# A graph layer and a mixture of experts on one core: the first stretch reordered, two comparisons moved to GpSimd

## The chip, the cores and the metric

The kernel runs on one core of a Trainium2 chip. Its engines are TensorE (PE in the profile), VectorE (DVE), ScalarE (ACT), GpSimd (POOL) and SyncE (SP), which only issues DMAs here. The metric is the device time of one execution in microseconds; less is better. Before the change the median of three runs is 647.42 us (647.40 to 647.75).

## The reference

Two layers with residuals. In the first, 1250 tokens of 768 features exchange messages over 20000 edges, sorted by destination; in the second, each token passes through the best 2 of 32 experts of four matrices each. The change touches only the first.

```python
x = x + gnn(_layernorm(x), W_fc, attn_l, attn_r, W_res, src, dst)
x = x + ffn(_layernorm(x), gate_w, W1, b1, W2, b2, W3, b3, Wl, bl)

# gnn: 12 heads of 64
ft = einsum('nhd,ed->nhe', h.reshape(n, 12, 64), W_fc)
a1 = einsum('nhd,hd->nh', ft, attn_l)
a2 = einsum('nhd,hd->nh', ft, attn_r)
e = leaky_relu(a1[src] + a2[dst], 0.2)
ee = exp(e - segment_max(e, dst)[dst])
alpha = ee / segment_sum(ee, dst)[dst]
agg = segment_sum(alpha[:, :, None] * ft[src], dst)
return relu(einsum('nhd,ed->nhe', h, W_res) + agg)
```

## The kernel before

Tokens are held in NT = 10 tiles of 128, edges in NE = 157 tiles of 128. Each engine has its own program, written out by hand in the order in which it runs; semaphores join them.

**First stretch, to the first gather.** SP loads x by tiles (L393), between tile 0 and tile 1 the edge lists, and at the end of its list sends the destinations modulo 128 through DRAM (L408, L409) and reads them back broadcast to all partitions, in four parts `OC` of 40, 40, 40 and 37 edge tiles, into `ohT` (L413). ScalarE issues fifteen DMAs for small weights (L1199 to L1208), then waits for VectorE. For each token tile VectorE runs `norm1`: two statistics (L653), their aggregate (L656), an addition (L657); ScalarE takes the root (L1212); VectorE inverts it (L659) and writes the normed tile into one of two buffers `ht` (L660). TensorE transposes that (`turn1`, L1417) into the two banks `duo`, ScalarE copies it to `hT` (L1217), TensorE multiplies it by `bdx` (L1448), which holds W_fc per pair of heads with the attention columns, and ScalarE writes the rows to `ftx` and `a2x` (L1225, L1228). SP stores each finished tile of rows to `edge_rows` in DRAM (L419).

GpSimd sets constants, then takes the first destination of each of 14 groups of edge tiles and subtracts it from the group's (L514, L518, tile `dd`). VectorE turns each part of `ohT` in place into a one-hot by comparing it with the partition's number (`compare`, L673). It takes part 0 behind the norm of tile 8 and the others behind the norm of tile 9, with the maxima of `dd` and a chain of small operations on the groups' first destinations between them.

Behind the last rows VectorE takes maxima and minima (L743, L744), TensorE turns them (L1453), VectorE tests them, sets a flag (L761) that says whether the usual path fits the data, and after a matmul that spreads the largest score writes the last quarter of `a2s` (L765).

**Edges.** GpSimd waits for the flag, `si`, `a2s` and all stored rows, and then gathers one edge tile after the other (L532) into a ring of 16 slots. TensorE multiplies one-hots of destinations with `sel` (L1473) for 10 edge tiles at a time; the first SPRE = 8 such sums go ahead of the edge matmuls, the others go between. VectorE and ScalarE read them (L826, L1268). In batches of four VectorE prepares scores (L784), ScalarE takes the exponential, VectorE multiplies the gathered rows (L796), TensorE adds them up by destination (L1490), VectorE adds groups into `agg` (L808).

**Later work.** Normalisation by the sums (L542 on GpSimd), the second layer norm (L929 to L950), the choice of experts (with `one_hots`, L562, on GpSimd) and 32 experts in turn.

Of the kernel before, what the change touches and what calls it, by code (L numbers as in the profile page):

```python
# [67 lines left out]
def gnn_moe_kernel(nc, x, src, dst, W_fc, attn_l, attn_r, W_res, gate_w,  # L68
# [29 lines left out]
    with ExitStack() as ctx:  # L98
# [66 lines left out]
        def bias_bank(t, i):  # L165
# [94 lines left out]
        limit = sb("limit", [1, 3])  # L260
        over = sb("over", [1, 3])
        over1 = sb("over1", [1, 1])
# [3 lines left out]
        mv = sb("mv", [P, 2])  # L266
        ve = sb("ve", [P, 1])
        sd = sb("sd", [P, 1])
        rstd = sb("rstd", [P, 1])
# [26 lines left out]
        (const_ready, const2_ready, pool_chain, dve_chain, edges_zeroed, edges_in, gnnw_zeroed, gnnw_in,  # L296
         small_in, edges_float, dmr_ready, dm_out, edges_turned, first_spread, first_taken, si_ready, ndm_ready,
         bd_turned, bd_ready, bda_done, bda_ready, var1_ready, sd1_ready, h_ready, h_turned, hT_ready,
         ft_done, ft_ready, h_out, oht_ready, red_ready, red_turned, top_ready, top_spread, flag2_ready,
# [10 lines left out]
             "const_ready const2_ready pool_chain dve_chain edges_zeroed edges_in gnnw_zeroed gnnw_in "  # L310
             "small_in edges_float dmr_ready dm_out edges_turned first_spread first_taken si_ready ndm_ready "
             "bd_turned bd_ready bda_done bda_ready var1_ready sd1_ready h_ready h_turned hT_ready "
             "ft_done ft_ready h_out oht_ready red_ready red_turned top_ready top_spread flag2_ready "
# [27 lines left out]
        SPRE = 8  # L341
        SBATCH = len(AB) - SPRE
        ZB = SBATCH + 2

        def sums_with(b):

            return range(SPRE + b, SPRE + b + 1) if b < SBATCH else ()

# [40 lines left out]

        @block.sync  # L390
        def _(sp):
# [3 lines left out]
            load_x(0)  # L395
            sp.wait_ge(edges_zeroed, 2)
# [6 lines left out]
            for t in range(1, NT):  # L403
                load_x(t)
# [5 lines left out]
                .then_inc(dm_out, 16)  # L410
            sp.wait_ge(dm_out, 32)
# [60 lines left out]
        def _(pool):  # L472
            g = nc.gpsimd
            ch = Chain(pool, pool_chain)

            g.memset(at[:, :, :, :], 0.0).then_inc(gnnw_zeroed, 1)
# [14 lines left out]
            ch.link(g.memset(eps[:, :], LN_EPS))  # L491
            ch.link(g.memset(limit[0:1, 0:1], MAX_RANGE))
            ch.link(g.memset(limit[0:1, 1:2], P - 0.5))
            ch.link(g.memset(limit[0:1, 2:3], 0.5))
# [25 lines left out]

            token_bound = pool.to_reg(NP - 1)
# [3 lines left out]
            with pool.If(pool.value_load(flags[0:1, 1:2]) < 1):  # L525
                pool.wait_ge(si_ready, 1)
                pool.wait_ge(a2s_ready, 1)
# [8 lines left out]
            with pool.Else():  # L536
                g.iota(iota_n, pattern=[[1, NP]], base=0, channel_multiplier=0,
                       allow_small_or_imprecise_dtypes=True).then_inc(wide_iota, 1)
                pool.wait_ge(wide_step, WEND)
# [106 lines left out]
        def _(dve):  # L646
# [4 lines left out]
            def norm(t, xin, hout, var_ready, sd_ready, done):  # L651
                for i in range(2):
                    link(v.bn_stats(bns[:, i, :], xin[:, i * F // 2:(i + 1) * F // 2]))  # L653

                dve.wait_ge(done, t)
                link(v.bn_aggr(mv[:, :], bns[:, :, :]))  # L656
                v.tensor_scalar(ve[:, :], mv[:, 1:2], LN_EPS, None, ALU.add).then_inc(var_ready, 1)  # L657
                dve.wait_ge(sd_ready, t + 1)
                link(v.reciprocal(rstd[:, :], sd[:, :]))  # L659
                v.tensor_scalar(hout, xin if len(hout.shape) == 2 else xin.rearrange("p (q c) -> p q c", c=C6),  # L660
                                mv[:, 0:1], rstd[:, 0:1], ALU.subtract, ALU.mult).then_inc(done, 1)

            def norm1(t):
                dve.wait_ge(x_in[t], 16 if t < NT - 1 else 32)
                if t >= 2:

                    dve.wait_ge(h_turned, t - 1)
                norm(t, base[:, t], ht[t % 2], var1_ready, sd1_ready, h_ready)

            def compare(k):  # L670
# [4 lines left out]

            norm1(0)
# [5 lines left out]
            v.tensor_copy(dmr[:, :, :], edges[:, 1:4:2, :]).then_inc(dmr_ready, 1)  # L682
            norm1(1)
            dve.wait_ge(edges_turned, 1)
# [3 lines left out]

            dve.wait_ge(bd_turned, 1)
            v.tensor_copy(bd0[:, :, :], banks[0][:, 0:P].rearrange("p (b e) -> p b e", b=2)).then_inc(bd_ready, 1)  # L690
            v.tensor_copy(bd1[:, :], banks[0][:, P:2 * P]).then_inc(bd_ready, 1)
            dve.wait_ge(bd_ready, 2)
            v.tensor_copy(bdx[:, :, 0:2 * D1].rearrange("p c (b e) -> p c b e", b=2)[:, :, :, 1:D1],
                          bd0[:, :, :].unsqueeze(1).broadcast_to([P, C6, 2, D])).then_inc(bda_ready, 1)
            dve.wait_ge(bda_done, 1)
            bda = banks[2][:, 0:4 * C6].rearrange("p (c k b) -> p c k b", c=C6, k=2)
            v.tensor_copy(bdx[:, :, 0:2 * D1:D1], bda[:, :, 0, :]).then_inc(bda_ready, 1)
            v.tensor_copy(bdx[:, :, 2 * D1:2 * DX], bda[:, :, 1, :]).then_inc(bda_ready, 1)

# [4 lines left out]
            norm1(2)  # L704
# [10 lines left out]
            for t in range(3, NT):  # L715
                norm1(t)
                if t == NT - 2:
                    dve.wait_ge(const_ready, 1)
                    compare(0)

            compare(1)
            dve.wait_ge(dd_ready, NG)
            v.tensor_reduce(red[:, 2:3], dd[:, :], AX.X, ALU.max).then_inc(red_ready, 1)
            v.tensor_reduce(red[:, 3:4], dd[:, :], AX.X, ALU.min).then_inc(red_ready, 1)
# [8 lines left out]
            compare(2)  # L733

# [457 lines left out]
        def _(act):  # L1192
# [39 lines left out]
            for t in range(NT):  # L1232
# [3 lines left out]
                if t >= 1:  # L1236
                    rows_out(t - 1)
# [532 lines left out]
```

## Time and profile before

| | us |
|---|---|
| median of three runs | 647.42 |
| the profiled execution | 645.89 |
| its span | 644.1 |
| PE busy | 564.9 (88%) |
| DVE busy | 380.1 (59%) |
| POOL busy | 282.7 (44%) |
| ACT busy | 226.5 (35%) |

The page gives busy time by engine, the span in 40 slices, the DMA queues, the chain of work that ended last and the costliest groups of instructions. An engine's share over the whole span says little about the first stretch, where the engines take turns; that is read from the chain in order of time and from the engines' own timelines. A group's mean duration includes what an instruction waits for once it has started, such as a port; its least duration doesn't. GpSimd's spans are rough.

### The profile page before, as it was taken

What the parts mean: (1) busy time and instruction counts of PE and PEld (TensorE: products, weight loads), DVE (VectorE), ACT (ScalarE), POOL (GpSimd) and SP (SyncE); (2) the same over time, 40 slices, a digit from 0 to 9 for tenths busy, and PEclk for the clock granted to TensorE, in tenths of its full rate; (3) what the DMA queues carried; (4) which work ended last, traced back from release to release, by engine and by line L of the source; (5) the groups of instructions that cost most, each with busy time, mean ns of one, the idle gap of its engine ahead of it and who ended that gap; (6) DMA issues with size and microseconds to landing.
All of it is one profiled execution on the core that took longest, in us unless ns stands there. A gap on an engine that the chain in (4) does not pass through costs nothing.

```text
span 644.1 us, 9921 instructions
## 1 busy us (share of the span) xinstructions
PE 564.9 (88%) x3125; PEld 421.6 (65%) x3125; DVE 380.1 (59%) x819; ACT 226.5 (35%) x588; POOL 282.7 (44%) x371
## 2 busy tenths in 40 slices
PE   0883799999999999977884999999999999999780
PEld 0872455555555555557774988888888888888430
DVE  3787789699889899979966122222222222222297
ACT  1463344844333333305532333333333333333100
POOL 2303777777776777229434233333333333331100
PEclk9995699999999999997965999999999999999955
DMA  8864988999988899422256399999999999994198
GB/s 246 302 267 144 311 310 313 351 396 315 312 310 290 305 312 310 168 88 117 98 184 206 99 312 342 344 321 319 337 320 333 307 340 333 316 328 164 43 360 355
DMA packets 58968, 175.97 MB, mean 273 GB/s; under 512 B 10303, under 2 KB 27095, under 8 KB 58419
## 3 DMA queue, kind: packets, MB, share of 16 engines
q1 hardware_dynamic: 38995, 95.90, 42.4%
q0 software_dynamic: 17680, 79.05, 34.4%
q10 hardware_dynamic: 2256, 0.56, 0.5%
q8 instruction: 18, 0.29, 0.2%
q14 instruction: 19, 0.16, 0.1%
HBM read 160.84 MB, written 24.45 MB: 288 GB/s over the span
## 4 chain that ended last, share of the span: by engine, by line
PE 72%; DVE 13%; issue 5%; DMA 4%; POOL 2%; ACT 2%; ACTq 1%; DVEq 0%; POOLq 0%; SPq 0%
PE bank L1490 28%; PE bank L1671 14%; PE bank L1638 13%; PE bank L1645 9%; PE duo L1417 4%; DMA ring<-edge_rows,si 2%; DVE xs L1181 2%; POOL ring L532 2%; DVE ring L950 2%; DVE aggw L929 1%; PE bank L1592 1%; DVE bns L653 1%; DVE ring L796 1%; DVE xs L1069 1%; DVE aggw L673 1%
## 5 line engine op out<-in xcount | busy, mean ns | idle before, releaser
L1490 PE MATMUL bank<-ring,ohr 128*128 128x390 f32 x628 | 210.7, 497 | 4.1 <-DVE ring L796 3.9
L532 POOL DMA_INDIRECT ring<-edge_rows,si x157 | 157.2, 1001 | 80.1 <-PE bank L1490 34.7
L1490 PEld LDWEIGHTS bank<-ring,ohr 128*128 128x128 f32 x628 | 119.8, 192 | 90.3 <-issue 7.6
L796 DVE TENSOR_TENSOR ring<-ring,duo 128x780 f32<-128x780 f32 x157 | 147.7, 964 | 1.2 <-ACT duo L1258 1.2
L595 POOL DMA_INDIRECT y<-ring,so x32 | 32.6, 1017 | 157.7 <-DVE ring L1090 150.2
L1083 DVE TENSOR_SCALAR ring<-bank,bT 128x128 f32<-128x128 f32 x64 | 22.2, 351 | 109.4 <-PE bank L1645 107.0
L1417 PE MATMUL duo<-ident,ring 128*128 128x128 f32 x312 | 48.8, 298 | 18.8 <-DVE ring L950 9.2
L1090 DVE TENSOR_SCALAR ring<-bank,slot_v 128x384 f32<-128x384 f32 x32 | 19.8, 618 | 74.9 <-PE bank L1671 74.9
L1417 PEld LDWEIGHTS duo<-ident,ring 128*128 128x128 f32 x312 | 39.4, 155 | 22.0 <-DVE ring L950 11.3
L1247 ACT ACTIVATE ohr<-iota_p,ndm 128x128 f32<-128x128 f16 x157 | 49.7, 387 | 6.7 <-DVE flags L761 6.7
L1638 PE MATMUL bank<-ring,aggw 128*128 128x128 f32 x384 | 46.4, 278 | 0.0
L1671 PE MATMUL bank<-aggw,ring 128*128 128x384 f32 x128 | 45.4, 498 | 0.5 <-DVE ring L1083 0.4
L1349 ACT ACTIVATE ring<-bank,bT 128x128 f32<-128x128 f32 x64 | 23.5, 367 | 62.9 <-PE bank L1638 62.9
L1638 PEld LDWEIGHTS bank<-ring,aggw 128*128 128x128 f32 x384 | 45.0, 195 | 0.0
L1258 ACT ACTIVATE duo<-z 128x48 f32<-128x48 f32 (+1 forms) x40 | 8.5, 212 | 94.9 <-DVE z L791 94.9
L587 POOL DMA_INDIRECT ring<-h,gi x28 | 29.6, 1058 | 22.3 <-POOL gi L584 22.3
L1358 ACT ACTIVATE ring<-bank,bT 128x128 f32<-128x128 f32 x64 | 23.5, 367 | 37.6 <-PE bank L1645 35.1
L1645 PEld LDWEIGHTS bank<-ring,aggw 128*128 128x128 f32 x256 | 32.3, 192 | 4.6 <-ACT ring L1358 0.6
L1645 PE MATMUL bank<-ring,aggw 128*128 128x128 f32 x256 | 34.0, 276 | 0.5 <-ACT ring L1358 0.5
L1671 PEld LDWEIGHTS bank<-aggw,ring 128*128 128x128 f32 x128 | 23.0, 190 | 15.2 <-DVE ring L1083 0.9
L808 DVE SCALAR_TENSOR_TENSOR aggw<-bank,m,aggw 128x390 f32 x56 | 31.0, 621 | 1.3 <-PE bank L1490 1.3
L1367 ACT ACTIVATE ring<-bank,slot_v 128x384 f32<-128x384 f32 x32 | 18.6, 580 | 37.6 <-PE bank L1671 37.6
(221 smaller groups left out, 752.2 us busy)
## 6 DMA issues: line engine op xcount, KB each, us to landing
aggw<-in_L_ffn_W SPq DMA_DIRECT2D x16, 768.0 KB, 4.6
aggw<-in_L_ffn_Wl SPq DMA_DIRECT2D x16, 768.0 KB, 9.7
aggw<-in_L_ffn_W SPq DMA_DIRECT2D x32, 256.0 KB, 6.0
ring<-y SPq DMA_DIRECT2D x9, 768.0 KB, 6.4
ring<-in_L_ffn_W SPq DMA_DIRECT2D x8, 768.0 KB, 4.8
ring<-in_L_ffn_Wl SPq DMA_DIRECT2D x8, 768.0 KB, 10.0
hres<-in_L_ffn_W SPq DMA_DIRECT2D x8, 768.0 KB, 4.8
hres<-in_L_ffn_Wl SPq DMA_DIRECT2D x8, 768.0 KB, 10.3
```

Of the source, the lines that this page charges most:

```text
L532: g.indirect_dma_start(ring[:, j % SLOTS * FX:(j % SLOTS + 1) * FX], None, h_dram, bass.IndirectOffsetOnAxis(si[:, j:j + 1], 0), bounds_ch ...
L587: g.indirect_dma_start(xg[b], None, h2_dram, bass.IndirectOffsetOnAxis(gi[b][:, 0:1], 0), bounds_check=token_bound, oob_is_err=False).then ...
L595: g.indirect_dma_start(y_dram, bass.IndirectOffsetOnAxis(so[b][:, 0:1], 0), ys[b], None, bounds_check=row_bound, oob_is_err=False).then_in ...
L796: v.tensor_tensor(G[:, k, :, 1:DX], G[:, k, :, 1:DX], w.unsqueeze(2).broadcast_to([P, H, D1]), ALU.mult).then_inc(mult_done, 1)
L808: v.scalar_tensor_tensor(a, pair(g, i), m[:, g:g + 1], a, ALU.mult, ALU.add)\
L1247: a.activation(ohr[:, j % SLOTS, :], iota_p[:, :], ACT.Abs, bias=ndm[:, j:j + 1])\
L1349: a.activation(hid[0][b][:, m, :], banks[m][:, 0:P], ACT.Gelu, bias=at_col(bT[:, 0, m, :], e)).then_inc(g1_ready, 1)
L1417: ins = T.transpose(duo[:, c // 3, P * (c % 3):P * (c % 3) + P], tile(c), ident[:, :])
L1490: ins = T.matmul(pair(g, i), ohr[:, j % SLOTS, :], G[:, j % SLOTS, i * HH:(i + 1) * HH, 1:DX], start=(j == GROUPS[g]), stop=(j == GROUPS[g ...
L1638: ins = T.matmul(banks[m][:, 0:P], part(w1s[s][:, c, :], m), xgT[b][:, c, :], start=(c == 0), stop=(c == C6 - 1))
L1645: ins = T.matmul(banks[2 + m][:, 0:P], part(w[:, c, :], m), xin[:, c, :], start=(c == 0), stop=(c == HC - 1))
L1671: ins = T.matmul(banks[4 + i][:, 0:F // 2], hid[2][b][:, c, :], wls[s][:, c, i * F // 2:(i + 1) * F // 2], start=(c == 0), stop=(c == HC - 1))
```

## The change

- ScalarE first loads the table of the root, by a root of a constant that nobody reads (`unread`), then issues only W_fc and `attn_l`. At the end of the stretch it does the same for the exponential. It also takes over three copies out of bank 1 (`gateT`, `bT`, `bd1`).
- SP loads tile 1 of x and `attn_r` ahead of the edge lists. The other small weights are issued between the store and the broadcast read of the destinations.
- VectorE's `norm1` is cut in two: `stats(t + 1)` is run ahead of `norm1(t)`, with two columns for mean, variance and root. All parts of the attention matrix are made before the edge lists are taken up. The range test on `dd` is done before the last rows are there; both others only test the scores.
- The largest and smallest score are spread and turned in one step, by two matmuls whose stationary operand is a broadcast column; VectorE reduces the product on all partitions and sets the flag before `a2s` is complete.
- GpSimd's gathers wait for the flag, `si` and the stored rows, no longer for `a2s`.
- Parts 2 and 3 of `ohT` are compared by GpSimd, behind its work on `dd` and ahead of its wait for the flag, under a semaphore of their own (`oht_made`); VectorE compares part 0 and part 1 behind the norm of tile 9.
- The first eight sums use four banks in turn instead of two, and TensorE waits for parts 2 and 3 only where a sum needs them.

```diff
+        def sum_bank(k):
+
+            return banks[(0, 1, 4, 5)[k % 4] if k < SPRE else k % 2]
...
             load_x(0)
+            load_x(1)
+            sp.wait_ge(gnnw_zeroed, 2)
+            load_attn(sp, 1, attn_r)
...
+            for b in range(2):
+                sp.dma_start(bdn[D * b:D * b + D, 1, D * b:D * b + D], W_res).then_inc(small_in, 16)
+            sp.dma_start(gate_n[:, :], gate_w).then_inc(small_in, 16)
+            for k, w in enumerate((b1, b2, b3)):
+                sp.dma_start(bn[:, k, :], w).then_inc(small_in, 16)
+            for r in range(3):
+                sp.dma_start(bln[r * NX:(r + 1) * NX, :], bl).then_inc(small_in, 16)
             sp.wait_ge(dm_out, 32)
             for k, (lo, hi) in enumerate(OC):
                 sp.dma_start(ohT[:, lo:hi, :].rearrange("p t e -> p (t e)"),
...
+            for k in range(2, 4):
+                lo, hi = OC[k]
+                pool.wait_ge(oht_in[k], 16)
+                g.tensor_scalar(ohT[:, lo:hi, :], ohT[:, lo:hi, :], iota_c[:, 0:1], None, ALU.is_equal)\
+                    .then_inc(oht_made, 1)
+
...
             pool.wait_ge(flag2_ready, 1)
             with pool.If(pool.value_load(flags[0:1, 1:2]) < 1):
                 pool.wait_ge(si_ready, 1)
-                pool.wait_ge(a2s_ready, 1)
...
-            def norm(t, xin, hout, var_ready, sd_ready, done):
+            def stats(t):
+                dve.wait_ge(x_in[t], 16 if t < NT - 1 else 32)
                 for i in range(2):
-                    link(v.bn_stats(bns[:, i, :], xin[:, i * F // 2:(i + 1) * F // 2]))
-
-                dve.wait_ge(done, t)
-                link(v.bn_aggr(mv[:, :], bns[:, :, :]))
-                v.tensor_scalar(ve[:, :], mv[:, 1:2], LN_EPS, None, ALU.add).then_inc(var_ready, 1)
-                dve.wait_ge(sd_ready, t + 1)
-                link(v.reciprocal(rstd[:, :], sd[:, :]))
-                v.tensor_scalar(hout, xin if len(hout.shape) == 2 else xin.rearrange("p (q c) -> p q c", c=C6),
-                                mv[:, 0:1], rstd[:, 0:1], ALU.subtract, ALU.mult).then_inc(done, 1)
+                    link(v.bn_stats(bns[:, i, :], base[:, t, i * F // 2:(i + 1) * F // 2]))
+                if t >= 2:
+
+                    dve.wait_ge(h_ready, t - 1)
+                link(v.bn_aggr(mv[:, t % 2, :], bns[:, :, :]))
+                v.tensor_scalar(ve[:, t % 2:t % 2 + 1], mv[:, t % 2, 1:2], LN_EPS, None, ALU.add).then_inc(var1_ready, 1)
 
             def norm1(t):
-                dve.wait_ge(x_in[t], 16 if t < NT - 1 else 32)
+                dve.wait_ge(sd1_ready, t + 1)
+                link(v.reciprocal(rstd[:, t % 2:t % 2 + 1], sd[:, t % 2:t % 2 + 1]))
                 if t >= 2:
 
                     dve.wait_ge(h_turned, t - 1)
-                norm(t, base[:, t], ht[t % 2], var1_ready, sd1_ready, h_ready)
+                v.tensor_scalar(ht[t % 2], base[:, t], mv[:, t % 2, 0:1], rstd[:, t % 2:t % 2 + 1], ALU.subtract, ALU.mult)\
+                    .then_inc(h_ready, 1)
...
+            stats(0)
+            stats(1)
             norm1(0)
...
+            stats(3)
+            norm1(2)
...
-            for t in range(3, NT):
+            for t in range(4, NT):
+                if t + 1 < NT:
+                    stats(t + 1)
                 norm1(t)
-                if t == NT - 2:
-                    dve.wait_ge(const_ready, 1)
-                    compare(0)
-
-            compare(1)
-            dve.wait_ge(dd_ready, NG)
-            v.tensor_reduce(red[:, 2:3], dd[:, :], AX.X, ALU.max).then_inc(red_ready, 1)
-            v.tensor_reduce(red[:, 3:4], dd[:, :], AX.X, ALU.min).then_inc(red_ready, 1)
+                if t == 6:
+                    dve.wait_ge(dd_ready, NG)
+                    v.tensor_reduce(red[:, 2:3], dd[:, :], AX.X, ALU.max).then_inc(red_ready, 1)
+                    v.tensor_reduce(red[:, 3:4], dd[:, :], AX.X, ALU.min).then_inc(red_ready, 1)
+
+            dve.wait_ge(const_ready, 1)
+            compare(0)
             link(v.tensor_copy(first_i[:, :], first[:, :]))
             link(v.tensor_single_scalar(first_t[:, :], first_i[:, :], 7, ALU.logical_shift_right))
             link(v.tensor_copy(first_tf[:, :], first_t[:, :]))
...
-            compare(2)
-
-            dve.wait_ge(small_turned, 1)
-            v.tensor_copy(gateT[:, :, :], banks[1][:, 0:C6 * NX].rearrange("p (c n) -> p c n", c=C6))\
-                .then_inc(smallT_ready, 1)
-            v.tensor_copy(bT[:, :, :, :].rearrange("p k c n -> p (k c n)"),
-                          banks[1][:, C6 * NX:C6 * NX + 3 * HC * NX]).then_inc(smallT_ready, 1)
-            compare(3)
+            dve.wait_ge(red_turned, 1)
+            for i, op in enumerate((ALU.max, ALU.min)):
+                ins = v.tensor_reduce(r4[0:1, i:i + 1], banks[0][0:1, i * P:(i + 1) * P], AX.X, op)
+            link(ins)
+            v.tensor_scalar(over[0:1, 0:1], r4[0:1, 0:1], P - 0.5, None, ALU.is_gt)
+            link(v.tensor_scalar(over[0:1, 1:2], r4[0:1, 1:2], -0.5, None, ALU.is_lt))
+            link(v.tensor_tensor(over[0:1, 2:3], over[0:1, 0:1], over[0:1, 1:2], ALU.max))
+            compare(1)
 
             dve.wait_ge(ft_ready, 4 * NT)
...
-            dve.wait_ge(red_turned, 1)
-            for i, op in enumerate((ALU.max, ALU.min, ALU.max, ALU.min)):
-                ins = v.tensor_reduce(r4[0:1, i:i + 1], banks[0][0:1, i * P:(i + 1) * P], AX.X, op)
-            link(ins)
-            dve.sem_inc(top_ready, 1)
-            v.tensor_tensor(over[0:1, 0:1], r4[0:1, 0:1], r4[0:1, 1:2], ALU.subtract)
-            v.tensor_copy(over[0:1, 1:2], r4[0:1, 2:3])
-            link(v.tensor_scalar(over[0:1, 2:3], r4[0:1, 3:4], -1.0, None, ALU.mult))
-            link(v.tensor_tensor(over[0:1, :], over[0:1, :], limit[0:1, :], ALU.is_gt))
-            link(v.tensor_reduce(over1[0:1, :], over[0:1, :], AX.X, ALU.max))
-            v.tensor_copy(flags[0:1, 1:2], over1[0:1, :]).then_inc(flag2_ready, 1)
             dve.wait_ge(top_spread, 1)
-            link(v.tensor_copy(a_top[:, :], banks[1][:, 0:1]))
+            v.tensor_reduce(a_top[:, :], duo[:, 0, 0:P], AX.X, ALU.max)
+            link(v.tensor_reduce(r4[0:1, 2:3], duo[0:1, 0, P:2 * P], AX.X, ALU.min))
+            link(v.tensor_tensor(r4[0:1, 3:4], a_top[0:1, :], r4[0:1, 2:3], ALU.subtract))
+            v.tensor_scalar(flags[0:1, 1:2], r4[0:1, 3:4], MAX_RANGE, over[0:1, 2:3], ALU.is_gt, ALU.max)\
+                .then_inc(flag2_ready, 1)
             link(v.tensor_scalar(m_all[:, :, :], a2, a_top[:, 0:1], None, ALU.add))
             v.scalar_tensor_tensor(a2s[:, :, 3 * H:4 * H], m_all[:, :, :], SLOPE, m_all[:, :, :], ALU.mult, ALU.max)\
...
+            act.wait_ge(eps_ready, 1)
+            a.activation(unread[:, 0:1], eps[:, :], ACT.Sqrt)
...
+            for b in range(2):
+                act.dma_start(bdn[D * b:D * b + D, 0, D * b:D * b + D], W_fc).then_inc(gnnw_in, 16)
+            load_attn(act, 0, attn_l)
+
+            def deviation(t):
+                act.wait_ge(var1_ready, t + 1)
+                a.activation(sd[:, t % 2:t % 2 + 1], ve[:, t % 2:t % 2 + 1], ACT.Sqrt).then_inc(sd1_ready, 1)
...
-            deviation(0, var1_ready, sd1_ready)
+            deviation(0)
+            deviation(1)
             for t in range(NT):
-                if t + 1 < NT:
-                    deviation(t + 1, var1_ready, sd1_ready)
                 turned(t)
+                if t + 2 < NT:
+                    deviation(t + 2)
                 if t >= 1:
                     rows_out(t - 1)
+            act.wait_ge(small_turned, 1)
+            a.activation(gateT[:, :, :], banks[1][:, 0:C6 * NX].rearrange("p (c n) -> p c n", c=C6), ACT.Copy)\
+                .then_inc(smallT_ready, 1)
+            a.activation(bT[:, :, :, :].rearrange("p k c n -> p (k c n)"),
+                         banks[1][:, C6 * NX:C6 * NX + 3 * HC * NX], ACT.Copy).then_inc(smallT_ready, 1)
+            a.activation(bd1[:, :], banks[1][:, 3 * P:4 * P], ACT.Copy).then_inc(smallT_ready, 1)
             rows_out(NT - 1)
+            act.wait_ge(const_ready, 1)
+            a.activation(unread[:, 1:2], zeros[:, :], ACT.Exp)
...
-                pe.wait_ge(oht_ready, len(OC))
+                pe.wait_ge(oht_ready, 2)
                 def spread(k):
 
                     lo, hi = AB[k]
-                    if k >= 2:
-                        pe.wait_ge(m_read, k - 1)
+                    if hi > OC[2][0]:
+                        pe.wait_ge(oht_made, 1 if hi <= OC[3][0] else 2)
+                    if k >= 4:
...
```

## Rows read from the trace of the kernel before

**Rows 1.** The page: shares of the chain that ended last, by line.
```profile
PE bank L1490 28%; PE bank L1671 14%; PE bank L1638 13%; PE bank L1645 9%; PE duo L1417 4%; DMA ring<-edge_rows,si 2%; DVE xs L1181 2%; POOL ring L532 2%; DVE ring L950 2%; DVE aggw L929 1%; PE bank L1592 1%; DVE bns L653 1%; DVE ring L796 1%; DVE xs L1069 1%; DVE aggw L673 1%
```
**Rows 2.** The chain in order of time: start us, us, what.
```profile
10.18 1.28 ACT L1212
...
11.91 0.68 DVE ring L660
...
44.19 0.68 DVE ring L660
...
56.26 0.86 issue
57.12 1.26 POOL ring L532
58.38 0.31 issue
58.68 0.99 POOL ring L532
...
76.43 0.25 DVE z L784
...
83.78 5.48 PE bank L1490 x16
```
**Rows 3.** Timeline of VectorE, first stretch: start us, us, engine, line, operation.
```profile
4.03 1.16 DVE L653 BATCH_NORM_STATS2 bns<-xs 128x6 f32<-128x384 f32 x2 [3.91 <-DMA xs<-in_x]
...
22.11 0.69 DVE L660 TENSOR_SCALAR ring<-xs,mv,rstd 128x768 f32<-128x768 f32 x1
...
44.79 1.55 DVE L673 TENSOR_SCALAR aggw<-aggw,iota_c 128x5120 bf16<-128x5120 bf16 x1
```
**Rows 4.** Timeline of ScalarE: the first of its fifteen DMA issues.
```profile
1.17 1.40 ACTq L1199 DMA_DIRECT2D ring<-in_L_gnn_attn_l  x2
```
**Rows 5.** Timeline of TensorE: first transposes and matmuls of the stage, and later ones.
```profile
20.97 1.52 PE L1417 MATMUL duo<-ident,ring 128*128 128x128 f32 x6 [1.05 <-ACT hres L1217]
22.27 2.85 PE L1448 MATMUL bank<-bdx,hres 128*128 128x132 f32 x12
...
42.38 1.52 PE L1448 MATMUL bank<-bdx,hres 128*128 128x132 f32 x12
```
**Rows 6.** Single lines of GpSimd: duration ns min/median/max, starts, forms.
```profile
L562 POOL TENSOR_SCALAR ohr<-iota_p,rank x3: 596/596/596, 332.5 to 333.7; 128x128 bf16<-128x128 f16 x3
...
L518 POOL TENSOR_SCALAR dd<-sd_t,first x14: 303/323/789, 21.8 to 26.1; 128x8 f32<-128x8 f32 x3, 128x7 f32<-128x7 f32 x2, 128x6 f32<-128x6 f32 x2, 128x43 f32<-128x43 f32 x1
...
L542 POOL TENSOR_TENSOR aggw<-aggw,rden x10: 1463/2154/2189, 286.2 to 303.9; 128x768 f32<-128x768 f32 x10
```
**Rows 7.** Groups of GpSimd by form: busy us, mean ns | idle before.
```profile
L569 POOL MEMSET ring<- 128x768 f32 x2 | 1.4, 728 | 0.0
L554 POOL TENSOR_TENSOR sm<-sm,mx 128x96 f32<-128x96 f32 x3 | 1.0, 349 | 0.0
...
L518 POOL TENSOR_SCALAR dd<-sd_t,first 128x17 f32<-128x17 f32 x1 | 0.8, 789 | 0.0
...
L518 POOL TENSOR_SCALAR dd<-sd_t,first 128x43 f32<-128x43 f32 x1 | 0.4, 426 | 0.1
```
**Rows 8.** Timeline of SP's queue: the broadcast reads are issued.
```profile
20.04 1.82 SPq L413 DMA_DIRECT2D aggw<-dst_cols  x4
```
**Rows 9.** Transfers into aggw in that window.
```profile
DMA to landing us min/median/max: 6.7/10.7/14.6
```
**Rows 10.** Timelines around 304: VectorE, then what GpSimd runs.
```profile
303.99 2.21 DVE L933 SCALAR_TENSOR_TENSOR xs<-aggw,xs 128x768 f32<-128x768 f32 x1
...
305.33 1.41 POOL L569 MEMSET ring<- 128x768 f32 x2
```
**Rows 11.** Single lines of VectorE: duration ns min/median/max.
```profile
L933 DVE SCALAR_TENSOR_TENSOR xs<-aggw,xs x10: 958/1020/2211, 288.8 to 326.1; 128x768 f32<-128x768 f32 x10
```
**Rows 12.** Windows: PE, PEld, DVE, ACT, POOL busy, granted clock, DMA.
```profile
57.00:74.00 17.00, 9.09 (x97) 6.48 (x98) 11.55 (x31) 6.86 (x19) 13.22 (x13) 0.50 0.79 263
```

## What the change should do to the time

> **What bounds the kernel now.** I began with the page's chain of work by line and then read it in order of time. Over the whole span TensorE's edge matmuls (L1490) are the largest share [rows 1], but the change leaves them as they are; it touches what lies ahead of the first gather. There the chain is [rows 2]: ScalarE issues its DMAs until 10.18, loads a table, and only then gives the first square root; VectorE ends the first layer norm at 12.6; nine more norms follow, each with two statistics, an aggregate, a round trip to ScalarE and a multiply, the last from 44.19 to 44.87; then comparisons of destinations, small work and an exchange of maxima between VectorE and TensorE; GpSimd starts the gathers at 57.12. One gather is issued each 1.30 us, and VectorE's next batch waits for what was gathered (76.43). So the first gather's start sets when the edge matmuls run without a gap (83.78), and from there all that follows. What the change does to the time is what it does to the 57.12, one to one, since neither the gathers' pace nor the work behind them is edited.
>
> **The part that should gain: the reordered first stretch.** ScalarE will load the table first (1.28) and issue four DMAs instead of fifteen (2.7 by their rows, against 9.0), so its first root no longer waits for 10.18 [rows 2, 4]. VectorE does both first statistics when x arrives (4.03 for tile 0; tile 1 is issued right behind, I take 5.6), 1.6 each, and ends the first norm at about 8.0 instead of 12.6. SP puts two attention loads ahead of the edge lists (1.4 by ScalarE's rows), and VectorE waits about 1.0 for the lists. From 8.0 on VectorE has: conversions 1.1; eight statistics of 1.6 (two of 0.57, aggregate 0.24, add 0.2) = 12.8; nine reciprocals and multiplies of 0.8 = 7.2; weights 1.3; spread lists 0.9; destinations 1.7; two reductions 0.5 (all but the tile's part are small copies of 0.2 to 0.6 each). The round trip to ScalarE (0.27 to 0.63 of VectorE's idle time per tile) is covered by the next tile's statistics. Sum 8.0 + 1.0 + 25.4 = 34.4 for the last norm, against 44.87 (one comparison of 1.46 was ahead of that and moves behind it). TensorE's transposes and matmuls of a tile take 0.7 and 1.5 [rows 5], 2.3 with their gap, and just keep up. Behind the last norm VectorE has one comparison 1.46, the first-destination chain 1.8, the range test 1.0 and one comparison 1.46 = 5.7, about what TensorE and ScalarE need to deliver the last rows (4.7 before, and three copies moved to ScalarE). Then reductions 0.5, splits 1.1, one reduction of the spread maxima 0.3, minimum, difference and flag 0.75: 2.65 to the flag, which no longer waits for ScalarE's or TensorE's other steps, as TensorE's two matmuls (four took 1.0) run beside the splits. GpSimd needs 0.9 from its last wait to its first gather [rows 2], and had 0.7 of the branch hidden before; I take 1.2 between the ends 0.9 and 1.6. Without the moved comparisons the flag would allow the first gather at about 34.4 + 5.7 + 2.65 + 1.2 = 44.0. The rows of h must have landed too: last issue at about 40.2, at 4.4 each to land in the median 44.6. So 44.6, 12.5 us early.
>
> **The part that should cost: two comparisons on GpSimd.** VectorE does one in 1.55 [rows 3]. The trace has GpSimd at the same kind of work: a comparison of 128 columns of 16-bit numbers with a column operand takes 0.596 undisturbed, and a two-column subtraction 0.303 [rows 6]. That is (596 - 303)/126 = 2.33 ns a column. For 5120 columns 0.3 + 11.9 = 12.2 us, for 4736 11.3, together C = 23.5 us. Bounds: GpSimd's two-input operation goes from 0.349 at 96 columns to 1.463 at 768, 1.66 ns a column, C = 16.7 [rows 6, 7]; its memset of 768 columns takes 0.728, at most 0.95 ns a column, C = 9.4; the 43-column subtraction, 0.426, gives 3.0 ns, C = 30 [rows 7]. I take the value of the same operation and types. A page of the Trainium skill prices it otherwise: GPSIMD Engine Reference, section 4.1, has one-input elementwise work at roughly line rate, which would be about 4.3 and 3.9 us by its 1.2 GHz; the trace's 0.596 for 128 columns speaks against it.
>
> When do they start? The third part of the broadcast must have landed. Before, SP issued the four at 20.04 to 21.86, when the list written to DRAM had landed, and they landed 6.7 to 14.6 later: I put the third at about 33 [rows 8, 9]. The list is ready 3.5 us earlier now, but the x tiles ahead of it move the same bytes and nine small loads come behind it; ends are 29 (all of the 3.5 and more) and 33 (nothing), and I take 31. VectorE is then at the norm of tile 8.
>
> **What VectorE does meanwhile** decides. Rows where both engines work in SBUF [rows 10, 11]: L933 takes 0.96 alone, but 2.21 when it starts at 303.99 beside GpSimd's L542, and ends 0.87 behind 305.33, where GpSimd's next kind of work starts. GpSimd's own L542 goes from 1.463 to 2.19, and a 17-column subtraction takes 0.789 where the median of its kind is 0.323, just where VectorE's L660 runs (22.11) [rows 3, 6, 7]. So I take it that L660, the norm's multiply, and a GpSimd instruction keep each other out for a whole instruction, and that the small operations and the statistics go on. The Trainium skill states this as a rule that speaks against the change: SBUF - State Buffer, section "SBUF: two separate sides", has the pair of ports shared by VectorE and GpSimd as an exclusive lock held for the full instruction. The trace agrees, with 2.21 against 0.96.
>
> The sum: GpSimd begins at 31.0 and ends the first at 43.2. VectorE's multiply for tile 8, due at 32.6, waits until 43.2 and is done at 43.9. GpSimd's second runs 43.9 to 55.2; tile 9's multiply waits for it and ends at N = 55.9. If instead GpSimd takes the pair again at once, both multiplies come at 54.5 and N is the same. If the broadcast lands later, the comparison left on VectorE is what waits, and the sum stays within 1.5. TensorE has stood for most of 20 us; its first round of the stage took 1.52 for the transposes and 2.85 for the matmuls where later matmuls took 1.52, and behind the next pause the granted clock was 0.50, its level of 1.2 GHz [rows 5, 12]. So behind N come 1.5 + 0.5 + 2.9 + 2.9 and ScalarE's 1.2 = 9.0 (5.3 if TensorE is quick, but then VectorE's own 5.7). 55.9 + 9.0 + 2.65 + 1.2 = 68.7, or 11.6 us later than 57.12. The wait of TensorE for the new semaphore costs nothing: the ninth sum is due well after the first gather, when GpSimd has left the comparisons. More banks for the sums and an early exponential table make the weights ready sooner, but the gathers set the pace (83.78 is 26.7 behind 57.12), so I count them as nothing; with no such cover the table load is worth 1.28.
>
> **Rivals.** R1: GpSimd is quick (C = 9.4, the memset's rate), but the exclusion holds. The multiply of tile 8 waits 3, that of tile 9 about 4.5, N = 31 + 9.4 + 1.4 = 41.8, TensorE stays quick; first gather at 41.8 + 5.7 + 2.65 + 1.2 = 51.3, 5.8 earlier: 641.6. For it: contiguous rows; against it: 0.596 for 128 columns. This is the case on the other side; it decides below about C = 12 to 15, where 31 + C + 14.2 (or 11.0 with TensorE quick) falls under 57.12. R2: the work is slow, but VectorE isn't kept out (the comparison is a streaming read that yields). Then only GpSimd is late: 31 + 23.5 = 54.5 and 1.7 to the first gather, 56.2, or 0.9 early: 646.5. Against it: the rows of L933 and of the 17 columns. R3: neither, all 12.5 is gained: 634.9. The forecast needs both, slow work and exclusion.
>
> **How the numbers follow.** The profiled execution has 645.89 (span 644.1), the median of the runs is 647.42, 1.5 above it. Forecast: 645.89 + 11.6 = 657.5 in its terms, 659.0 as a median. With C = 16.7 it is 6.8 less (652.2), with C = 30 6.5 more (665.5); the landing moves it by 2 either way, and so its own range is 651 to 667. Chances: forecast 0.68, R1 0.12, R2 0.10, R3 0.08, something else 0.02. The range reaches from R2 to the forecast's upper end, 645.5 to 667, and leaves out R1 and R3. What can be told from no change is about 0.2%, 1.3 us: faster 0.22 (R1, R3 and the rest), same 0.08 (R2), slower 0.70.
>
> **What would show it.** In the changed kernel's trace: the first norm's multiply ends near 8.0; two GpSimd comparisons of 12.2 and 11.3 us; L660's successor for tiles 8 and 9 lasting about 11 us each instead of 0.68, or a gap ahead of them; long waits of TensorE for those; the first gather near 68.7, and the distance to 83.78's successor still 26 to 27. I am wrong if the comparisons last 4 or 5 us, if multiplies of 0.68 stand beside them, or if the broadcast lands only after the last norm and other work has gone ahead of it.

## The result and the profile after

The changed kernel takes 657.61 us (median of 4; 657.03 to 657.96) where the kernel before takes 647.41: a ratio of 1.0173, 95% interval 1.0155 to 1.0191, 10.2 us slower. The profiled execution has a span of 656.2 against 644.1. The forecast was 659.0.

The chain in order of time for the changed kernel (start us, us, what) answers to [rows 2]:

```profile
32.48 0.40 DVE ring L691
32.87 12.63 issue
...
45.68 12.41 DVE ring L691
58.09 0.04 issue
58.14 1.54 PE duo L1423 x6
...
64.62 0.38 DVE red L773
...
67.03 0.21 DVE flags L785
...
68.75 1.26 POOL ring L555
...
96.44 5.48 PE bank L1516 x16
```

L691 is the norm's multiply (L660 before), L555 the gather, L1516 the edge matmuls. The first gather starts at 68.75 instead of 57.12, 11.63 later. The last long block of edge matmuls without a gap (436 of them) starts at 150.86 instead of 139.03, 11.83 later, so almost nothing is won or lost between. The first edge matmuls are 27.7 behind the first gather (96.44 - 68.75) where they were 26.7 behind it, but of that 1.0 only 0.2 is left when the long block starts. Behind it the two executions differ by 0.3.

The timeline of VectorE, changed kernel:

```profile
7.04 0.68 DVE L691 TENSOR_SCALAR ring<-xs,mv,rstd 128x768 f32<-128x768 f32 x1
...
30.79 1.15 DVE L678 BATCH_NORM_STATS2 bns<-xs 128x6 f32<-128x384 f32 x2
...
32.29 0.15 DVE L687 RECIPROCAL rstd<-sd 128x1 f32<-128x1 f32 x1
32.48 13.10 DVE L691 TENSOR_SCALAR ring<-xs,mv,rstd 128x768 f32<-128x768 f32 x1
45.50 0.14 DVE L687 RECIPROCAL rstd<-sd 128x1 f32<-128x1 f32 x1
45.68 12.40 DVE L691 TENSOR_SCALAR ring<-xs,mv,rstd 128x768 f32<-128x768 f32 x1
58.00 1.53 DVE L697 TENSOR_SCALAR aggw<-aggw,iota_c 128x5120 bf16<-128x5120 bf16 x1
```

and GpSimd's groups by form (busy us, mean ns), with the start of the pair from its timeline:

```profile
L542 POOL TENSOR_SCALAR aggw<-aggw,iota_c 128x5120 bf16<-128x5120 bf16 x1 | 13.2, 13220 | 7.9 <-DMA aggw<-dst_cols 7.9
L542 POOL TENSOR_SCALAR aggw<-aggw,iota_c 128x4736 bf16<-128x4736 bf16 x1 | 12.5, 12527 | 0.0
```
```profile
31.94 25.73 POOL L542 TENSOR_SCALAR aggw<-aggw,iota_c 128x5120 bf16<-128x5120 bf16 x2 [7.91 <-DMA aggw<-dst_cols]
```

Eight multiplies take 0.68 as before, two take 13.10 and 12.40. They have their operands: the root is there, and the reciprocals ahead of them ran in 0.15. The timeline counts such an instruction as busy for all of its wait, as it has been issued; that is why VectorE's busy share went up (59% to 61%) though it does less work. The chain puts the first wait down to "issue" (32.87, 12.63 us) and the second to VectorE's L691 (45.68, 12.41 us); it names GpSimd for neither. The one at 32.48 ends 0.42 behind the end of GpSimd's first comparison (31.94 + 13.22 = 45.16). GpSimd's second shows as issued at 45.14, but has to wait for that multiply to end at 45.58; it ends at 57.67, and the multiply of tile 9 ends at 58.08.

### The profile page after: what moved, and what is told of

Same layout as the page of the kernel before. It is cut to its first block, busy times and chain, and to the rows that moved or that the text cites. A ratio compares the mean times of both kernels' runs of the same rounds, so it can differ in the third digit from the quotient of the medians.

```text
span 656.2 us, 9914 instructions
## 1 busy us (share of the span) xinstructions
PE 572.7 (87%) x3125; PEld 429.9 (66%) x3125; DVE 399.0 (61%) x812; ACT 228.0 (35%) x593; POOL 308.4 (47%) x370
## 4 chain that ended last, share of the span: by engine, by line
PE 74%; DVE 13%; issue 6%; POOL 2%; DMA 2%; ACT 1%; SPq 1%; DVEq 0%; POOLq 0%; ACTq 0%
PE bank L1516 29%; PE bank L1697 13%; PE bank L1664 13%; PE bank L1671 9%; PE duo L1423 4%; DVE ring L691 3%; POOL ring L555 2%; DVE xs L1204 2%; PE bank L1618 2%; DVE ring L973 1%; DVE xs L1092 1%; DVE aggw L952 1%; DVE bns L678 1%; DMA ring<-edge_rows,si 1%; PE bank L1569 1%
## 5 line engine op out<-in xcount | busy, mean ns | idle before, releaser
L1516 PE MATMUL bank<-ring,ohr 128*128 128x390 f32 x628 | 210.5, 497 | 6.0 <-DVE ring L819 6.0
L555 POOL DMA_INDIRECT ring<-edge_rows,si x157 | 157.2, 1001 | 60.6 <-issue 30.9
L1516 PEld LDWEIGHTS bank<-ring,ohr 128*128 128x128 f32 x628 | 119.8, 192 | 92.2 <-issue 8.3
L1372 ACT ACTIVATE ring<-bank,bT 128x128 f32<-128x128 f32 x64 | 23.5, 367 | 63.4 <-PE bank L1664 63.4
L1381 ACT ACTIVATE ring<-bank,bT 128x128 f32<-128x128 f32 x64 | 23.5, 367 | 37.6 <-PE bank L1671 35.1
## 6 DMA issues: line engine op xcount, KB each, us to landing
aggw<-in_L_ffn_Wl SPq DMA_DIRECT2D x16, 768.0 KB, 10.2
```

Source lines behind the costliest of these rows:

```text
L555: g.indirect_dma_start(ring[:, j % SLOTS * FX:(j % SLOTS + 1) * FX], None, h_dram, bass.IndirectOffsetOnAxis(si[:, j:j + 1], 0), bounds_ch ...
L1372: a.activation(hid[0][b][:, m, :], banks[m][:, 0:P], ACT.Gelu, bias=at_col(bT[:, 0, m, :], e)).then_inc(g1_ready, 1)
L1516: ins = T.matmul(pair(g, i), ohr[:, j % SLOTS, :], G[:, j % SLOTS, i * HH:(i + 1) * HH, 1:DX], start=(j == GROUPS[g]), stop=(j == GROUPS[g ...
```

## The experiments

The first four ask whether it is the two instructions on GpSimd that cost, and how. Each ratio is to executions of the kernel before that were taken with it: 7 with a median of 646.57 us for e1, e2, e4 and e5, 23 with a median of 646.19 for e3, e6, e7 and e8.

**e1: both comparisons back on VectorE.**

```diff
-            for k in range(2, 4):                      # GpSimd
...
-                ... g.tensor_scalar(ohT[:, lo:hi, :], ...).then_inc(oht_made, 1)
...
             compare(1)
+            compare(2)
+            compare(3)
```

> The changed kernel with the two moved comparisons back on VectorE, behind its comparison of part 1; all else as changed. Theory (GpSimd's two instructions keep VectorE's multiplies out for their whole length): without them the multiplies of tiles 8 and 9 take 0.68 and the last ends near 34.0; two comparisons of 1.5 more follow, flag near 45.3, first gather 46.8, that is 22 us earlier than the 68.75 of the changed kernel and 10.3 earlier than before: 636 as a median. Rival A (the reordering itself is what costs, the long multiplies are an effect of something else, such as the broadcast landing on their buffers): the multiplies stay long or the stretch ends near 60: 650 to 657. Rival B (only the lateness of GpSimd counts): about 636 too, so that this run alone does not tell it from the theory.

Measured: 635.25 us against 646.57, ratio 0.9835 (0.9815 to 0.9856). VectorE's timeline:

```profile
32.72 0.68 DVE L686 TENSOR_SCALAR ring<-xs,mv,rstd 128x768 f32<-128x768 f32 x1
33.31 1.55 DVE L692 TENSOR_SCALAR aggw<-aggw,iota_c 128x5120 bf16<-128x5120 bf16 x1
...
38.23 4.38 DVE L692 TENSOR_SCALAR aggw<-aggw,iota_c 128x5120 bf16<-128x5120 bf16 x3
...
45.25 0.20 DVE L782 TENSOR_SCALAR flags<-r,over 1x1 int32<-1x1 f32 x1
```

The last norm ends at 33.40, the flag is there at 45.45, the first gather starts at 47.35. The reordering alone gains 11 us; the move loses it and 10 more (0.9835 to 1.0173 is 3.4%). Rival A, that the reordering is what costs, falls.

**e2: the two comparisons left out.** GpSimd only waits until both parts have landed; the sums from edge tile 80 on use plain destination numbers.

```diff
...
-                g.tensor_scalar(ohT[:, lo:hi, :], ohT[:, lo:hi, :], iota_c[:, 0:1], None, ALU.is_equal)\
-                    .then_inc(oht_made, 1)
+            pool.sem_inc(oht_made, 2)
```

> The changed kernel without the comparisons of parts 2 and 3: they are left out, and GpSimd only waits for both parts to land, so the sums from edge tile 80 on use plain destination numbers. Theory: last multiply ends near 34.0, flag near 42.4, first gather at 44 to 45 (the stored rows must have landed), 634. It gives what the two comparisons cost wherever they stand: 23 to 24 us on GpSimd against 2 to 3 on VectorE. If the broadcast's landing were what VectorE waits for, the time would stay near 657.

Measured: 636.81 (two executions), ratio 0.9853 (0.9826 to 0.988): no faster than e1, and 2.8 above what I expected. The chain shows what takes over:

```profile
40.75 6.24 DMA edge_rows<-ring
...
47.89 1.26 POOL ring L553
```

The flag was set at 43.37, but the last stored rows, issued at 40.75, landed only at 46.99. The DMA engines had no gap until 44 (a share of 1.04 at 398 GB/s from 40 to 44, 0.23 from 44 to 48): the broadcast reads, issued from 19.80 on, landed up to 15.7 later, and the stores, issued behind them, took 12.0 in the median. So in these executions the two comparisons on VectorE cost nothing that can be seen, for that transfer sets the start without them. On GpSimd they cost 68.75 - 47.89 = 20.9 us of the first gather's start.

The landing isn't the same in the two profiles. The broadcast reads were issued at 17.74 in e1's profile and at 19.80 in e2's, ahead of all that the two kernels have different; in e1 the same DMA share is down to 0.11 by 43 to 44, in e2 only by 45 to 46. With e1's transfers e2's first gather could have come some 2 us earlier, an estimate: the flag allows it 1.9 behind 43.37, as in e1 (47.35 - 45.45).

**e4: the same work on GpSimd in eight pieces.**

```diff
-            for k in range(2, 4):
-                lo, hi = OC[k]
-                pool.wait_ge(oht_in[k], 16)
+            for lo, hi in AB[SPRE:]:
+                pool.wait_ge(oht_in[2 if hi <= OC[3][0] else 3], 16)
```

> The changed kernel with GpSimd's two comparisons (40 and 37 edge tiles) cut into eight of 10 edge tiles (the last of 7), same work. Theory: VectorE gets in between two pieces, so no multiply waits longer than one piece, 1280 columns at 2.5 ns plus 0.3 = 3.5 us; multiplies of tiles 8 and 9 last about 3.5 to 4 each instead of 13.1 and 12.4, last one ends near 40. GpSimd's own work is 27 us and ends near 61 to 63, as it has to wait for VectorE's in turn; first gather 62.5 to 65, 651 to 654. Rival (VectorE is not kept out by the port but waits for something else that ends at 45.5 and 58.0): the multiplies still end near 45.5 and 58, time 657 to 659. Rival B (GpSimd's lateness only): multiplies of 0.68, first gather at 32 + 27 + 1.5 = 60.5.

Measured: 655.38, ratio 1.0135 (1.0115 to 1.0156), first gather at 66.74. VectorE's timeline:

```profile
32.60 3.34 DVE L690 TENSOR_SCALAR ring<-xs,mv,rstd 128x768 f32<-128x768 f32 x1
35.87 0.14 DVE L686 RECIPROCAL rstd<-sd 128x1 f32<-128x1 f32 x1
36.05 3.68 DVE L690 TENSOR_SCALAR ring<-xs,mv,rstd 128x768 f32<-128x768 f32 x1
39.65 4.80 DVE L696 TENSOR_SCALAR aggw<-aggw,iota_c 128x5120 bf16<-128x5120 bf16 x1
44.37 0.16 DVE L754 CAST first_i<-first 128x14 int32<-128x14 f32 x1
44.56 3.29 DVE L755 TENSOR_SCALAR first_t<-first_i 128x14 int32<-128x14 int32 x1
47.89 3.46 DVE L756 CAST first_tf<-first_t 128x14 f32<-128x14 int32 x1
...
54.88 3.46 DVE L758 CAST first_t<-first_tf 128x14 int32<-128x14 f32 x1
58.37 0.95 DVE L759 SCALAR_TENSOR_TENSOR first_r<-first_tf,first 128x14 f32<-128x14 f32 x1
59.35 0.23 DVE L760 TENSOR_SCALAR m<-first_r,iota_c 128x14 f32<-128x14 f32 x1
```

GpSimd's pieces run from 32.00 to 60.80, seven of 1280 columns and a last one of 896, from 58.28 on. The same multiplies now last 3.34 and 3.68 and are over at 39.7 instead of 58.1. Nothing but the length of GpSimd's instructions was changed, so what they wait for is the end of the instruction that runs there. The time missed my expectation by 1.4 us and the first gather by 1.7: I had let the 14-column operations go on, but the four at 44.56 to 54.88 are stopped like the wide ones. VectorE, let in for 0.2 us at a time, spends 44.56 to 59.3 on five operations that take 1.0 together in e1.

Not every small operation is stopped, and not every one for the whole piece. L759, which has two inputs, takes 0.95 instead of 0.17, but is over at 59.32, 1.48 ahead of the end of GpSimd's last piece. L760 and its neighbour, comparisons of 14 columns, run beside that piece in the 0.23 that they take in e1. What sets them apart from the four wasn't tried.

**e5: the move alone, in the kernel before.**

```diff
             link(v.tensor_scalar(m1[:, :], first_r[:, :], iota_c[:, 0:1], None, ALU.is_gt))
-            compare(2)
...
-            compare(3)
...
+            for k in range(2, 4):                      # GpSimd, behind dd
...
+                ... g.tensor_scalar(ohT[:, lo:hi, :], ...).then_inc(oht_made, 1)
```

> The kernel before with nothing but the move: parts 2 and 3 compared by GpSimd behind its work on dd, under their own semaphore, the first stretch in the old order. Theory: part 2 has landed near 33, GpSimd runs 13.2 us; VectorE's multiply of tile 6 (34.8 before) waits for it to about 46, that of tile 7 for the second to about 59; tiles 8 and 9 and the rest follow, first gather 76 to 80 instead of 57.12, time 666 to 670. Rival B (only GpSimd's lateness counts, VectorE goes on): first gather at 33 + 25.3 + 1.5 = 59.8, time 650, with multiplies of 0.68. Rival A (the reordering costs): time near 647.

Measured: 667.03, ratio 1.031 (1.0283 to 1.0338), first gather at 79.29. VectorE's timeline:

```profile
32.68 0.68 DVE L667 TENSOR_SCALAR ring<-xs,mv,rstd 128x768 f32<-128x768 f32 x1
35.33 12.56 DVE L667 TENSOR_SCALAR ring<-xs,mv,rstd 128x768 f32<-128x768 f32 x1
47.81 1.13 DVE L660 BATCH_NORM_STATS2 bns<-xs 128x6 f32<-128x384 f32 x2
...
49.85 10.55 DVE L667 TENSOR_SCALAR ring<-xs,mv,rstd 128x768 f32<-128x768 f32 x1
...
62.35 0.68 DVE L667 TENSOR_SCALAR ring<-xs,mv,rstd 128x768 f32<-128x768 f32 x1
```

GpSimd starts at 34.26 here and lasts the same 25.72. The stopped multiplies are now those of tiles 6 and 7, with two more norms still to come. The same two instructions, without the reordering, delay the first gather by 22.2 us (57.12 to 79.29). R2, that only GpSimd is late, falls: GpSimd alone would have been free at 60.

The next two change the dose.

**e3: GpSimd compares half the columns.** Only the first 64 of 128 columns of each edge tile; the rest is left out.

```diff
-                g.tensor_scalar(ohT[:, lo:hi, :], ohT[:, lo:hi, :], iota_c[:, 0:1], None, ALU.is_equal)\
+                g.tensor_scalar(ohT[:, lo:hi, 0:P // 2], ohT[:, lo:hi, 0:P // 2], iota_c[:, 0:1], None, ALU.is_equal)\
```

> The changed kernel with GpSimd comparing only the first 64 of the 128 columns of each edge tile in parts 2 and 3 (the rest is left out, so the sums from edge tile 80 on are not the reference's). Theory: the instructions last 0.3 + 2560 * 2.5 ns = 6.7 and 6.2 us, the multiplies of tiles 8 and 9 about 6.5 each, the last ends near 46, first gather 56 to 58, about 12 us under the changed kernel: 645 to 647. If a fixed wait stood behind the 13 us, the time would stay near 657.

Measured: 645.7, ratio 0.9984 (0.9965 to 1.0003), first gather at 56.12. GpSimd's instructions take 7.18 and 6.55. The first was issued at 32.52, when the multiply of tile 8 had already begun (32.39), so what is stopped is different from what I wrote, though the sum is not:

```profile
32.39 0.68 DVE L691 TENSOR_SCALAR ring<-xs,mv,rstd 128x768 f32<-128x768 f32 x1
33.17 6.93 DVE L691 TENSOR_SCALAR ring<-xs,mv,rstd 128x768 f32<-128x768 f32 x1
40.03 7.54 DVE L697 TENSOR_SCALAR aggw<-aggw,iota_c 128x5120 bf16<-128x5120 bf16 x1
```

**e8: only part 3 on GpSimd**, part 2 on VectorE behind part 1.

```diff
-            for k in range(2, 4):
+            for k in range(3, 4):                      # GpSimd
...
             compare(1)
+            compare(2)
```

> The changed kernel with part 2 back on VectorE (behind part 1) and only part 3 on GpSimd. Theory: part 3 lands near 34.5, when the multiplies of all tiles are done (33.4) or nearly so; GpSimd then runs 12.1 us to 46.6 and VectorE is stopped at its next two-port operation, the comparison of part 0 or the 14-column operations behind it, for that time. Then 1.6 + 1.0 + 3.0 of work, 2.65 to the flag, 1.5 to the first gather: 56 to 57, time 645 to 647, the whole gain of the reordering (11 us) given back by one instruction. Rival (only multiplies are stopped, small operations are not): first gather near 48 to 49, 637.

Measured: 645.53, ratio 0.9984 (0.997 to 0.9998), first gather at 56.11. All norms and the 14-column operations are done when GpSimd starts at 36.69. GpSimd's timeline, then VectorE's:

```profile
36.69 12.26 POOL L542 TENSOR_SCALAR aggw<-aggw,iota_c 128x4736 bf16<-128x4736 bf16 x1 [13.12 <-DMA aggw<-dst_cols]
```
```profile
37.91 0.14 DVE L768 TENSOR_SCALAR over<-r 1x1 f32<-1x1 f32 x1
37.98 0.13 DVE L769 TENSOR_SCALAR over<-r 1x1 f32<-1x1 f32 x1
38.15 9.72 DVE L770 TENSOR_TENSOR over<-over 1x1 f32<-1x1 f32 x1
47.90 3.85 DVE L698 TENSOR_SCALAR aggw<-aggw,iota_c 128x5120 bf16<-128x5120 bf16 x2
```

The stopped operation is a maximum of two single numbers: 9.72 us, where it takes 0.15 otherwise. It is over at 47.87, 1.08 ahead of the end of GpSimd's instruction (48.95), and the comparison behind it, 2.39 instead of 1.55, waits for that end. One instruction on GpSimd that replaces 1.45 us of VectorE's work gives back nearly all that the reordering gains. The times are as expected, the place isn't: I had named the comparison of part 0 or the 14-column operations. The single-column operations with one input (0.14 and 0.13) passed unharmed, and the first operation with two inputs from SBUF did not.

The last two try to better e1, by taking comparisons from ahead of the flag. GpSimd compares nothing, as in e1.

**e6: part 3 on VectorE within the first batch. e7: part 2 also behind the first eight sums.**

```diff
             compare(1)
+            compare(2)                  # e6; in e7 behind the loop of the first sums
...
                         for i in range(BT):
                             weigh(js[i])
+                        compare(3)      # e6 and e7
                         for i in range(3):
                             prep(1, i)
```

> All four comparisons on VectorE, as in e1, but that of part 3 moved behind the first gathers, into the first batch between the weighing and the preparation of the second. Theory: flag 1.5 us earlier (43.8), first gather 45.4 unless the stored rows land later (they landed at 46.99 in e2); the comparison itself falls into VectorE's wait for the second batch. 633.5 to 635, 0 to 1.5 under e1. If the gathers slow down because VectorE's comparison keeps GpSimd from writing descriptors, one gather takes 1.5 us longer and the gain is gone: 635.

> All four comparisons on VectorE, parts 2 and 3 both behind the first gathers: part 2 behind the first eight sums, part 3 as in e6. Theory: the flag would be there at 42.4, but the stored rows land between 44 and 47, so the first gather is at 45 to 48, no earlier than in e6; part 2 then delays VectorE's first batch by up to 1.5. 633.5 to 636, not better than e6.

Measured: e6 637.41, ratio 0.9862 (0.9835 to 0.9888); e7 638.41, ratio 0.9882 (0.9857 to 0.9907). Neither is better than e1 (0.9835; the interval of e6 meets it, e7's only begins above e1's end), and both are 2.4 above the upper end of what I expected. The chain of e6 shows the same limit as e2:

```profile
41.44 5.52 DMA edge_rows<-ring
...
47.86 1.26 POOL ring L549
```

The flag comes 1.4 us earlier than in e1 and the rows don't. In e7 they landed sooner (first gather at 46.22), yet the block of 436 matmuls starts at 130.35 against 129.88 in e1. What took the lead away is in GpSimd's timelines, e6 and then e7:

```profile
61.13 2.21 POOL L549 DMA_INDIRECT ring<-edge_rows,si  x1 [0.30 <-issue]
```
```profile
54.34 2.02 POOL L549 DMA_INDIRECT ring<-edge_rows,si  x1 [0.30 <-issue]
...
60.58 1.75 POOL L549 DMA_INDIRECT ring<-edge_rows,si  x1 [0.30 <-issue]
```

These are the gathers that run beside the late comparisons (VectorE's timelines have those at 61.02 in e6, 53.94 and 59.92 in e7); others take 1.00. The twelfth gather starts at 61.97 in e1, at 63.65 in e6 and at 62.63 in e7. So the exclusion holds the other way too, as my expectation for e6 had it as a risk. The rows land early or late with the issue of the broadcast reads: at 17.74 in e1 and 17.90 in e7, but at 19.76 in e6 and 19.80 in e2. No edited instruction stands ahead of that issue; with one profile of each kernel, why it differs stays open.

| kernel | GpSimd compares | first gather us | ratio to before |
|---|---|---|---|
| before | nothing | 57.12 | 1 |
| changed | parts 2, 3 | 68.75 | 1.0173 |
| e4 | parts 2, 3 in eight pieces | 66.74 | 1.0135 |
| e8 | part 3 | 56.11 | 0.9984 |
| e6 | nothing, part 3 late | 47.86 | 0.9862 |
| e2 | left out | 47.89 | 0.9853 |
| e1 | nothing | 47.35 | 0.9835 |
| e5 (old order) | parts 2, 3 | 79.29 | 1.031 |

## Why the prediction came out as it did

**What bounds the stretch.** Held: the time followed the first gather's start. From e1 to the changed kernel it moves by 21.4 us, and 3.4% of 647 is 22. The exceptions are e6 and e7, where comparisons stand behind it.

**The gain of the reordering.** The first norm ended at 7.72 (8.0 forecast), the last at 33.40 in e1 (34.4). The flag without the two comparisons was there at 43.37 in e2 (42.75 by my terms). One term was mis-sized: I had the last stored rows land 4.4 behind their issue, so at 44.6, and they took 6.24, to 46.99. My 12.5 us for the bare reordering is therefore too much; e2 shows 57.12 - 47.89 = 9.2, in an execution with late transfers. It had no part in the forecast's own sum, but it is R3's, and it decides what a better kernel can gain.

**GpSimd's price.** The size was 23.5 and is 25.3 (13.22, and 12.09 from 45.58 to 57.67). The last piece of e4, 896 columns in 2.52, gives with the 128 columns in 0.596 [rows 6] (2.520 - 0.596)/768 = 2.51 ns a column, where I had 2.33 from 2 and 128 columns. The bounds from the two-input operation and the memset were no good neighbours. By the line rate of the Trainium skill's GPSIMD Engine Reference, section 4.1, the pair would be over in about 8.2, an estimate (4.3 and 3.9). The trace has three times that.

**The start** was 31.94, not 31.0, and the exclusion came as forecast: tiles 8 and 9, whole instructions, statistics undisturbed (in e5 a pair at 47.81 takes 1.13 beside GpSimd's second comparison), and N, the end of tile 9's multiply, was 58.08 instead of 55.9. The rule of the Trainium skill (SBUF - State Buffer, "SBUF: two separate sides") is that the shared pair of ports goes to one of the two "for the whole instruction". For the multiplies the trace agrees, and e4 shows that part: the wait shrinks with the instruction, from 13.10 to 3.34. The two operations with two inputs came free earlier, 1.48 (e4) and 1.08 (e8) ahead of the end that the trace gives GpSimd's instruction; why is open, and GpSimd's spans are rough.

**One step failed in part: that the small operations go on.** Single-column ones with one input did, and so did two comparisons of 14 columns (0.23 each, at 59.35 and 59.62 in e4). Four other 14-column ones (3.3 to 3.5 each in e4), one with two inputs (0.95) and a single-column one with two inputs (9.72 in e8) did not. In the changed kernel GpSimd was done before their turn, so this cost the forecast nothing; e4's expectation missed for it.

**Behind N** I had 9.0 to the last rows and it was 6.5 (58.08 to 64.62). The windows of the changed kernel (length, then PE, PEld, DVE, ACT, POOL busy, granted clock, DMA share, GB/s):

```profile
50.00:57.00 7.00, 0.00 (x0) 0.00 (x0) 7.00 (x1) 0.87 (x4) 7.00 (x1) 0.50 0.14 58
57.00:60.00 3.00, 1.86 (x9) 1.70 (x10) 2.93 (x5) 0.28 (x1) 0.67 (x1) 0.50 0.00 0
60.00:64.00 4.00, 3.35 (x25) 3.16 (x24) 3.41 (x12) 2.55 (x12) 0.00 (x0) 0.86 0.03 10
```

and TensorE's matmuls of the last two tiles:

```profile
59.90 3.45 PE L1469 MATMUL bank<-bdx,hres 128*128 128x132 f32 x24
```

The granted clock was at its lower level (1.2 GHz) while TensorE stood and for its transposes (1.54), as I had it, but at the upper one for most of 60 to 64, so that two tiles' matmuls took 3.45 and not 5.8. That is the mis-sized term. It and N's lateness (+2.2) nearly cancel, with 1.5 for GpSimd's start instead of 1.2; that the first gather came at 68.75 for 68.7 is partly luck. The profiled execution came to 657.96 for 657.5. In the median 1.4 us were off, because the profiled execution of the changed kernel lies 0.3 above its own median and that of the kernel before 1.5 below.

**The rivals.** R1 needed a comparison under C = 12 to 15; e3, at 13.7, is where it breaks even, as worked out: its first gather came at 56.12 for 57.12 before. R2 and R3 needed no exclusion; e4 and e5 rule that out.

## What to carry to other kernels

Work for GpSimd isn't free because GpSimd is idle: price it per column from a row of the same operation (here 2.5 ns, against 0.3 on VectorE), and then ask which of VectorE's instructions fall into its span. Here the norm's multiply, the wide comparison, four casts and scalar operations of 14 columns and operations with two inputs stood, the multiply and the comparison until GpSimd's instruction was over; statistics, reciprocals and single columns with one input did not. A VectorE instruction whose duration jumps while its neighbours' stay is the sign; the chain puts that time down to VectorE or to "issue", and VectorE's busy share hides it. Before moving work off an engine, take it out altogether once (e2): here it left 636.81 against 635.25 with the two comparisons on VectorE (e1), so there were at best some 2 us to gain by moving them.

## What was not expected of the hardware

- A maximum of two single values on one partition stood for 9.72 us beside a GpSimd instruction (e8), while one-input operations of one column ran in 0.13. It came free 1.08 ahead of that instruction's end.
- A VectorE instruction that waits gets in after the GpSimd instruction, even when the next one is already issued there (at 45.14, held behind a multiply until 45.58; the same between all pieces in e4). So pieces shorten each wait, but not the sum, if there are many small operations: 66.74 against 68.75.
- A comparison of 16-bit numbers on GpSimd costs about the same 2.5 ns for each further column up to 5120 ((13.22 - 2.52)/4224 = 2.53 from 896 columns on); longer instructions do not run quicker.
- GpSimd waits for VectorE too: a gather's instruction takes 1.75 to 2.21 instead of 1.00 beside a comparison of 1.5 on VectorE (e6, e7).
